# Layer 3 attention: weighted sums per batch on four column groups, the next group's chain in bank 0 and the outputs in bank 1

## The chip, the cores and the metric

One core of one Trainium2 chip runs the kernel. The metric is the device time of one execution in microseconds, as the median of several runs. The engines that matter are TensorE (PE in the profile, with its weight loads as PEld), VectorE (DVE), ScalarE (ACT) and GpSimd (POOL); each runs its own queue in order and waits on semaphores that the others raise.

## The reference

Eight layers act on x of shape 16 x 128 x 128 (batch, position, feature), each as `x = x + tanh(gate) * layer(layernorm(x))`. The change concerns the seventh, a 16-head attention of the normalised x over a context, with LoRA corrections that the kernel folds into its weights:

```python
Q = lora(q, Wq, bq, Aq, Bq)  # then split into 16 heads of 8
K = lora(k, Wk, bk, Ak, Bk)
V = lora(v, Wv, bv, Av, Bv)
scores = einsum('bhqd,bhkd->bhqk', Q, K) / sqrt(8)
scores = where(mask == 0, -1e9, scores)
attn = softmax(scores)
out = einsum('bhqk,bhkd->bhqd', attn, V)   # heads joined to 128 features
return einsum('btd,od->bto', out, Wo) + bo
```

## The kernel before

The 16 batches are taken in 4 groups of 4. Keys, queries and values of a group are one product each over 512 columns. The 16 heads of a batch are split into 4 sets of 4; a set m is a unit of work of 4 x 128 x 128 scores, and there are 64 of them. A step n takes two sets, 2n and 2n + 1; a group has 8 steps, a half of a group (two batches) has 4, and there are 32 steps with 3 more to drain. `i, at = divmod(n, 8)` gives group and place.

The path of a set: TensorE adds the mask and the scores into one of banks 4 to 7 (`scores`, L2007 the mask, L2012 the scores), two steps ahead of its use. VectorE takes the maxima (`maxima`, L1919). ScalarE takes four exponentials of 128 x 128 each (`exponentials`, L1865) into one of four buffers, and VectorE sums them (`sums`, L1924). TensorE transposes them into bank 2 or 3 (`turn_p`, L2021). The transposed set is copied to one of six buffers (`turned_p`), one set in four by VectorE (L1930), the others by ScalarE (L1873). TensorE then multiplies values by it (`weighted`, L2035). One call of `weighted` serves the two sets of a step, 8 products, each into 32 partitions of bank 1, so two column groups by turns. An fp32 product is two records of the trace, so a call is 16 records; a transpose is one record.

After the 8 sets of a half, VectorE takes the reciprocals of the sums (L1934). TensorE turns them (`turn_r`, L2042), ScalarE copies the result (`turned_r`, L1877), TensorE spreads it over the partitions (`spread_r`, L2047), ScalarE copies that (`spread_r`, L1881), VectorE multiplies bank 1 by it (`outputs`, L1939), TensorE projects with the bias (`project`, L2053 and L2056), and VectorE adds to x (`update`, L1948). Of these, the turned and spread reciprocals and the projection all lie in bank 0.

Bank 0 also serves the next group: the transposes of its normalised x (`turn_pe`, L307, copied by ScalarE at L313), queries (L1991, copied at L1856), values (L1995, copied by VectorE at L1915) and the keys of the group after it (L1987, copied at L1852). So waits keep the two chains apart in bank 0.

The order on each engine is written out by hand in one loop over n. On TensorE a step is, in order: the next group's transposes (at 3) or keys (at 7), `turn_p(n)`, `scores(n + 2)`, values (at 4), `spread_r` (n mod 4 = 1), `project` (n mod 4 = 2), `weighted(n - 2)`, queries (at 3), `turn_r` (n mod 4 = 0). `turn_p(n)` waits for the exponentials of its two sets and for the copies of the two sets before. On ScalarE a step is:

```python
exponentials(2 * n)          # waits for the maxima, and for turn_p four sets back
turned_p(2 * n - 2)
spread_r(half)               # n mod 4 = 2
exponentials(2 * n + 1)
turned_p(2 * n - 1)          # unless VectorE has it
turned_r(half)               # n mod 4 = 1
queries(i + 1)               # at 4
```

On VectorE it is the sums of both sets, the reciprocals at the end of a half, its copy, the maxima of the step two ahead, then values, `outputs` and `update` where they fall, and the statistics and application of the next group's layer norm at places 0 and 2.

Of the kernel before, what the change touches and what calls it, by code (L numbers as in the profile page):

```python
# [30 lines left out]
GB = 4  # L31
# [97 lines left out]
def build(nc, x_in, ctx_in, ctxT_in, cell_in, seq_in, imask_in, pack_in, out, layers=LAYERS):  # L129
    with ExitStack() as stack:  # L130
# [1643 lines left out]
        c_pT = work(6, 4, S)  # L1774
# [72 lines left out]
        def l3a_act(act, ended):  # L1847
# [21 lines left out]
            def turned_p(m):  # L1869
                act.wait_ge(l3a_pT_psum, m + 1)  # L1870
                if m >= 6:
                    act.wait_ge(l3a_av, m // 2 - 2)
                act.activation(c_pT[:, m % 6, :, :], by4(2 + m % 2), ACT.Copy).then_inc(l3a_pT_act, 1)  # L1873

            def turned_r(half):
                act.wait_ge(l3a_rT_psum, half + 1)
                act.activation(c_rT[:, half % 2, :], bank[0][0:32, 0:S], ACT.Copy).then_inc(l3a_rT, 1)  # L1877

            def spread_r(half):
                act.wait_ge(l3a_R_psum, half + 1)  # L1880
                act.activation(c_R[:, half % 2, :], bank[0][:, 0:256], ACT.Copy).then_inc(l3a_R, 1)  # L1881
# [5 lines left out]
            for n in range(NP + 3):  # L1887
                i, at = divmod(n, GP)
                half = n // HP - 1
                if at == 4 and i + 1 < NG:  # L1890
                    turned_act(act, L3A, i + 1)
# [6 lines left out]
                if n % HP == 2 and half >= 0:  # L1898
                    spread_r(half)
                if n < NP:  # L1900
                    exponentials(2 * n + 1)
                if 0 < n <= NP and not l3a_by_dve(2 * n - 1):
                    turned_p(2 * n - 1)
                if n % HP == 1 and half >= 0:
                    turned_r(half)
                if at == 4 and i + 1 < NG:
                    queries(i + 1)

        def l3a_dve(dve, ended):
# [16 lines left out]
            def turned_p(m):  # L1926
                dve.wait_ge(l3a_pT_psum, m + 1)
                if m >= 6:
                    dve.wait_ge(l3a_av, m // 2 - 2)
                dve.tensor_copy(c_pT[:, m % 6, :, :], by4(2 + m % 2)).then_inc(l3a_pT_dve, 1)  # L1930
# [5 lines left out]
            def outputs(half):  # L1936
                dve.wait_ge(l3a_R, half + 1)
                dve.wait_ge(l3a_av, HP * half + HP)
                dve.tensor_tensor(c_oT[:, half % 2, :], bank[1][:, 0:256], c_R[:, half % 2, :], ALU.mult).then_inc(l3a_oT, 1)  # L1939

            def update(half):
# [6 lines left out]
                last = dve.scalar_tensor_tensor(xs, bank[0][:, 0:256], tg[:, L3A:L3A + 1], xs, ALU.mult, ALU.add)  # L1948
# [10 lines left out]
            for n in range(NP + 3):  # L1959
# [12 lines left out]
                if at == 4 and i + 1 < NG:  # L1972
# [12 lines left out]
        def l3a_pe(pe):  # L1985
# [38 lines left out]
            def weighted(n):  # L2024

                half = n // HP
                l3a_copied(pe, 2 * n + 1)
                if n % GP == 0:
                    pe.wait_ge(l3a_v, n // GP + 1)
                if n % HP == 0 and half:  # L2030
                    pe.wait_ge(l3a_oT, half)
                for g in range(4):
                    for m in (2 * n, 2 * n + 1):
                        b, j = divmod(m % NQ, 4)
                        last = pe.matmul(bank[1][32 * j:32 * j + 32, b % 2 * S:(b % 2 + 1) * S],  # L2035
                                         c_v[:, m // NQ % 2, b * 4 + j, 32 * g:32 * g + 32], c_pT[:, m % 6, g, :],
                                         start=(g == 0), stop=(g == 3))
                last.then_inc(l3a_av, 1)

            def turn_r(half):  # L2040
                pe.wait_ge(l3a_r, half + 1)
                pe.transpose(bank[0][0:32, 0:S], c_r[:, half % 2, :], W("ident")).then_inc(l3a_rT_psum, 1)  # L2042

            def spread_r(half):
                pe.wait_ge(l3a_rT, half + 1)
                for b in range(2):
                    last = pe.matmul(bank[0][:, b * S:(b + 1) * S], W("l3_sel", b * S, S), c_rT[:, half % 2, :],  # L2047
# [3 lines left out]
            def project(half):  # L2051
                pe.wait_ge(l3a_oT, half + 1)
                pe.matmul(by4(0)[:, 0:2, :], onesb[0:96, :], c_bo[:, :].unsqueeze(1).to_broadcast([96, 2, 128]),  # L2053
                          start=True, stop=False)
                for b in range(2):
                    last = pe.matmul(by4(0)[:, b, :], c_oT[:, half % 2, b * S:(b + 1) * S], W("l3_WoT"),  # L2056
# [13 lines left out]
            for n in range(NP + 3):  # L2070
                i, at = divmod(n, GP)
                half = n // HP - 1
                if at == 3 and i + 1 < NG:
                    if i:
                        pe.wait_ge(x_updated, X0 + 4 * L3A + i)
                    else:
                        pe.wait_ge(l3a_q, 1)
                    turn_pe(pe, L3A, i + 1)
                if at == 7 and i + 2 < NG:
# [295 lines left out]
```

## Time and profile before

| | before |
|---|---|
| median of 3 runs | 883.96 us (882.48 to 884.61) |
| profiled execution | 883.91 us, span 881.8 us |
| TensorE busy | 660.9 us, 75% |
| TensorE weight loads busy | 433.6 us, 49% |
| VectorE busy | 541.8 us, 61% |
| ScalarE busy | 363.4 us, 41% |
| GpSimd busy | 173.4 us, 20% |
| granted TensorE clock, mean | 0.814 of full |

The span is the time from the first to the last instruction of the profiled execution; the rest of its 883.91 us lies around it. Busy shares are means over eight layers with different limits, so they say little about one of them. Layer 3 attention runs from its first scores at 695.33 us to the start of the last layer's transposes at 839.23 us, some 144 us. A timeline row gives the start from the begin of the span, the length from the first start to the last end of consecutive records of one kind, engine, line, operation, tiles and shapes, the count, and in brackets idle time of the engine just before with what ended it. A matmul's end is modelled and records overlap, so the cost of a block is the distance from its start to the next block's start.

### The profile page before, as it was taken

Reading aid. Unit: us, or ns where it says so; the run is one execution under the profiler, and the core shown is the slowest. Engines: PE = TensorE matmul, PEld = TensorE weight load, DVE = VectorE, ACT = ScalarE, POOL = GpSimd, SP = SyncE. Lnnn points to the kernel's source line nnn. Section 1 sums busy time; section 2 is a strip of 40 time slices with the busy share of each in tenths; the row PEclk is TensorE's granted clock in tenths of the full one; section 3 lists DMA queues with packets and bytes.
Section 4 is the critical chain, followed back from the end, with each engine's and each line's share of the span. In section 5 each row is a group of like instructions: output and inputs, shape, how many; then the busy total and the mean of one; then the engine's idle time right before and its main releaser. Section 6 shows DMA issues by size and latency. Waiting matters only on the chain.

```text
span 881.8 us, 11090 instructions
## 1 busy us (share of the span) xinstructions
PE 660.9 (75%) x3677; PEld 433.6 (49%) x3677; DVE 541.8 (61%) x1238; ACT 363.4 (41%) x861; POOL 173.4 (20%) x167
## 2 busy tenths in 40 slices
PE   3655920369947868766988878699988789999988
PEld 2543400347734333334867664465657355556655
DVE  4577588558966465542265555566665478688743
ACT  4121568501103433333233222355656566777611
POOL 1110700048703022034000100232223201100000
PEclk9875865579978687685555558799999999999999
DMA  9300000000000000000000000000000000000000
GB/s 348 135 0 1 0 0 0 0 1 1 1 0 1 0 0 0 0 0 1 0 0 0 1 0 1 0 2 1 1 1 2 0 2 1 1 1 1 2 12 36
DMA packets 2780, 12.26 MB, mean 14 GB/s; under 512 B 432, under 2 KB 560, under 8 KB 2608
## 3 DMA queue, kind: packets, MB, share of 16 engines
q1 hardware_dynamic: 2736, 11.69, 3.4%
q8 instruction: 25, 0.41, 0.2%
q14 instruction: 19, 0.16, 0.1%
HBM read 10.64 MB, written 1.05 MB: 13 GB/s over the span
## 4 chain that ended last, share of the span: by engine, by line
PE 44%; issue 25%; DVE 20%; POOL 4%; ACT 4%; DMA 1%; SPq 0%; DVEq 0%; POOLq 0%; ACTq 0%
PE bank L1643 4%; PE bank L1374 3%; PE bank L1389 3%; DVE xn L263 2%; PE bank L1734 2%; PE bank L878 2%; PE bank L1690 2%; PE bank L1723 2%; PE bank L1705 2%; PE bank L730 2%; PE bank L718 2%; PE bank L307 2%; PE bank L2012 2%; PE bank L1645 1%; POOL area L975 1%
## 5 line engine op out<-in xcount | busy, mean ns | idle before, releaser
L293 POOL TENSOR_TENSOR rstd<-var,minus_half 128x4 f32<-128x4 f32 x28 | 30.2, 1078 | 341.3 <-DVE var L246 341.3
L1865 ACT ACTIVATE area<-bank,area 128x128 f32<-128x128 f32 x256 | 74.1, 401 | 6.0 <-DVE area L1919 5.9
L1919 DVE TENSOR_REDUCE area<-bank 128x4 f32<-128x512 f32 x64 | 41.1, 685 | 32.1 <-PE bank L2012 32.1
L307 PE MATMUL bank<-pack,xn 128*128 128x128 f32 x112 | 23.4, 346 | 48.6 <-DVE xn L263 28.6
L730 PE MATMUL bank<-area 128*128 128x128 f32 x96 | 15.2, 336 | 54.7 <-DVE area L695 54.7
L1477 ACT ACTIVATE area<-bank,area 128x128 f32<-128x128 f32 x128 | 36.2, 375 | 29.0 <-DVE area L1560 29.0
L1630 POOL TENSOR_TENSOR area<-area 128x512 f32<-128x512 f32 x32 | 32.6, 1040 | 72.5 <-DVE area L1551 72.5
L307 PEld LDWEIGHTS bank<-pack,xn 128*128 128x128 f32 x112 | 15.9, 176 | 60.0 <-issue 29.2
L730 PEld LDWEIGHTS bank<-area 128*128 128x128 f32 x96 | 14.8, 249 | 55.7 <-DVE area L695 55.7
L975 POOL TENSOR_TENSOR area<-area 128x512 f32<-128x512 f32 x16 | 20.7, 1293 | 109.1 <-DVE area L1034 102.4
L2021 PE MATMUL bank<-pack,area 128*128 128x128 f32 x256 | 36.8, 281 | 5.8 <-ACT area L1873 5.0
L1924 DVE TENSOR_REDUCE area<-area 128x4 f32<-128x512 f32 x64 | 40.8, 679 | 0.3
L801 POOL TENSOR_TENSOR area<-ctx,k_rot 128x512 f32<-128x512 f32 x32 | 40.9, 1312 | 0.0
L1643 PE MATMUL bank<-xnT,pack 128*128 128x512 f32 x64 | 38.0, 699 | 3.8 <-DVE area L1526 2.6
L1526 DVE COPY area<-bank 128x512 f32<-128x512 f32 x24 | 16.5, 690 | 37.7 <-PE bank L1643 29.7
L928 ACT ACTIVATE area<-bank 128x512 f32<-128x512 f32 x32 | 19.1, 597 | 45.5 <-PE bank L1085 26.5
L1085 PE MATMUL bank<-pack,area 128*128 128x512 f32 x64 | 37.8, 674 | 0.0
L263 DVE TENSOR_SCALAR xn<-x_all,mean,rstd 128x128 f32<-128x128 f32 (+1 forms) x96 | 34.0, 455 | 5.9 <-POOL rstd L293 5.8
L878 PE MATMUL bank<-area,pack 128*128 128x512 f32 x64 | 32.7, 643 | 5.3 <-POOL area L801 5.3
L2012 PE MATMUL bank<-area 32*128 32x512 f32 x128 | 36.6, 649 | 0.0
L2021 PEld LDWEIGHTS bank<-pack,area 128*128 128x128 f32 x256 | 28.5, 142 | 15.8 <-ACT area L1865 9.7
L1034 DVE TENSOR_TENSOR area<-area 128x512 f32<-128x512 f32 x32 | 21.3, 690 | 23.2 <-POOL area L975 12.8
(323 smaller groups left out, 1618.8 us busy)
## 6 DMA issues: line engine op xcount, KB each, us to landing
pack<-in_pack SPq DMA_DIRECT2D x1, 4310.0 KB, 22.6
out<-x_all SPq DMA_DIRECT2D x4, 256.0 KB, 2.3
x_all<-in_x SPq DMA_DIRECT2D x1, 768.0 KB, 7.7
area<-in_cell SPq DMA_DIRECT2D x1, 768.0 KB, 9.1
area<-in_seq SPq DMA_DIRECT2D x1, 768.0 KB, 10.2
ctxT<-in_ctxT SPq DMA_DIRECT2D x1, 768.0 KB, 11.5
ctx<-in_ctx SPq DMA_DIRECT2D x1, 768.0 KB, 12.7
pack<-in_pack SPq DMA_DIRECT2D x1, 576.0 KB, 13.1
```

The costliest lines, as they stand in the source:

```text
L263: last = dve.tensor_scalar(xn[:, b, :], group(x_all, i, b, 1), mean[:, b:b + 1], rstd[:, b:b + 1], ALU.subtract, ALU.mult)
L307: last = pe.transpose(by4(0)[:, b, :], src[:, b, :], W("ident"))
L730: last = pe.matmul(by4(1 + k)[:, b, :], q[:, c, b * 128:b * 128 + 128], f_wT[:, 6 + c, :], start=(c == 0), stop=(c == C0 - 1))
L801: pool.tensor_tensor(r_kv[:, n, :].rearrange("p (d h e) -> p d h e", d=DH8, h=8), l1a_half(v, n, False), l1a_half(k, n, True), ALU.mult).t ...
L878: pe.matmul(bank[(i * NK + n) % 6][:, :], W("causalT"), r_kv[:, n, :], start=True, stop=True).then_inc(l1a_sum_psum, 1)
L1085: pe.matmul(bank[4 + m % 2][:, :], e_x1[:, b, :], W("l1_expertT", half * 512, 512), start=False, stop=True)\
L1643: last = pe.matmul(out, w, xnT[:, :, :], start=True, stop=True)
L1865: last = act.activation(c_p[:, m % 4, g, :], by4(4 + m % 4)[:, g, :], ACT.Exp, bias=c_nmax[:, m % 4, g:g + 1])
L1919: dve.tensor_reduce(c_nmax[:, m % 4, :], by4(4 + m % 4), AX_X, ALU.max, negate=True).then_inc(l3a_max, 1)
L1924: dve.tensor_reduce(c_sum[:, m // 8 % 2, at:at + 4], c_p[:, m % 4, :, :], AX_X, ALU.add).then_inc(l3a_sum, 1)
L2012: pe.matmul(by4(4 + m % 4), c_qT[rows, i % 2, b * S:(b + 1) * S], c_kpad[rows, i % 2, :, b * S:(b + 1) * S], start=False, stop=True).then_ ...
L2021: last = pe.transpose(by4(2 + m % 2)[:, g, :], c_p[:, m % 4, g, :], W("ident"))
```

## The change

The weighted sums of a half are two calls, one for each batch, in place of four, one for each step. A call takes four sets, 16 products in the order of all four column groups for each of the four head places (`for g`, `for j`). Calls stand in steps 3, 5, 7 and so on, at the place of the old calls. The transposed sets get eight buffers in place of six, and their reuse waits on whole calls.

Bank 1's first 256 columns hold the outputs as before. Its other 256 columns now hold the turned reciprocals, the spread reciprocals and the projection, which were in bank 0. A call for the first batch of a half waits for the update of the half before; a call for the second batch waits until ScalarE has copied the spread reciprocals of the same half (`l3a_R`). `turn_r` has no further wait.

Bank 0 is left to the next group's chain: transposes at place 4 (from 3), queries at 5 (from 3), values at 6 (from 4), keys at 7 as before; each waits for the copy of what was in the bank before it.

On ScalarE the copy of the turned reciprocals moves from the end of steps n mod 4 = 1 to the end of steps n mod 4 = 0. The copy of the spread reciprocals moves from between the two exponential blocks of n mod 4 = 2 to behind the second one of n mod 4 = 1. The copy of the next group's transposes moves to the end of place 4, that of the queries to the end of place 5. On VectorE the copy of the values moves from place 4 to 6.

```diff
--- before.py
+++ after.py
@@ -1771,7 +1771,7 @@
-        c_pT = work(6, 4, S)
+        c_pT = work(8, 4, S)
@@ -1868,17 +1868,17 @@
 
             def turned_p(m):
                 act.wait_ge(l3a_pT_psum, m + 1)
-                if m >= 6:
-                    act.wait_ge(l3a_av, m // 2 - 2)
-                act.activation(c_pT[:, m % 6, :, :], by4(2 + m % 2), ACT.Copy).then_inc(l3a_pT_act, 1)
+                if m >= 8:
+                    act.wait_ge(l3a_av, m // 4 - 1)
+                act.activation(c_pT[:, m % 8, :, :], by4(2 + m % 2), ACT.Copy).then_inc(l3a_pT_act, 1)
 
             def turned_r(half):
                 act.wait_ge(l3a_rT_psum, half + 1)
-                act.activation(c_rT[:, half % 2, :], bank[0][0:32, 0:S], ACT.Copy).then_inc(l3a_rT, 1)
+                act.activation(c_rT[:, half % 2, :], bank[1][0:32, 256:256 + S], ACT.Copy).then_inc(l3a_rT, 1)
 
             def spread_r(half):
                 act.wait_ge(l3a_R_psum, half + 1)
-                act.activation(c_R[:, half % 2, :], bank[0][:, 0:256], ACT.Copy).then_inc(l3a_R, 1)
+                act.activation(c_R[:, half % 2, :], bank[1][:, 256:512], ACT.Copy).then_inc(l3a_R, 1)
 
@@ -1887,23 +1887,23 @@
             for n in range(NP + 3):
                 i, at = divmod(n, GP)
                 half = n // HP - 1
-                if at == 4 and i + 1 < NG:
-                    turned_act(act, L3A, i + 1)
                 if at == 0 and 0 < i < NG - 1:
                     keys(i + 1)
                 if n < NP:
                     exponentials(2 * n)
                 if 0 < n <= NP:
                     turned_p(2 * n - 2)
-                if n % HP == 2 and half >= 0:
-                    spread_r(half)
                 if n < NP:
                     exponentials(2 * n + 1)
+                if n % HP == 1 and half >= 0:
+                    spread_r(half)
                 if 0 < n <= NP and not l3a_by_dve(2 * n - 1):
                     turned_p(2 * n - 1)
-                if n % HP == 1 and half >= 0:
+                if n % HP == 0 and half >= 0:
                     turned_r(half)
                 if at == 4 and i + 1 < NG:
+                    turned_act(act, L3A, i + 1)
+                if at == 5 and i + 1 < NG:
                     queries(i + 1)
 
         def l3a_dve(dve, ended):
...
@@ -1935,7 +1935,7 @@
 
             def outputs(half):
                 dve.wait_ge(l3a_R, half + 1)
-                dve.wait_ge(l3a_av, HP * half + HP)
+                dve.wait_ge(l3a_av, 2 * half + 2)
                 dve.tensor_tensor(c_oT[:, half % 2, :], bank[1][:, 0:256], c_R[:, half % 2, :], ALU.mult).then_inc(l3a_oT, 1)
 
             def update(half):
@@ -1945,7 +1945,7 @@
                 else:
                     dve.wait_ge(l3a_y, i + 1)
                 xs = group(x_all, i, half % 2 * 2, 2)
-                last = dve.scalar_tensor_tensor(xs, bank[0][:, 0:256], tg[:, L3A:L3A + 1], xs, ALU.mult, ALU.add)
+                last = dve.scalar_tensor_tensor(xs, bank[1][:, 256:512], tg[:, L3A:L3A + 1], xs, ALU.mult, ALU.add)
                 if half % 2 == 0:
                     last.then_inc(l3a_half, 1)
                     dve.wait_ge(l3a_half, i + 1)
@@ -1969,7 +1969,7 @@
                 if n + 2 < NP:
                     maxima(2 * n + 4)
                     maxima(2 * n + 5)
-                if at == 4 and i + 1 < NG:
+                if at == 6 and i + 1 < NG:
                     values(i + 1)
                 if n % HP == 1 and half >= 0:
                     outputs(half)
@@ -2021,39 +2021,42 @@
                         last = pe.transpose(by4(2 + m % 2)[:, g, :], c_p[:, m % 4, g, :], W("ident"))
                     last.then_inc(l3a_pT_psum, 1)
 
-            def weighted(n):
-
-                half = n // HP
-                l3a_copied(pe, 2 * n + 1)
-                if n % GP == 0:
-                    pe.wait_ge(l3a_v, n // GP + 1)
-                if n % HP == 0 and half:
-                    pe.wait_ge(l3a_oT, half)
+            def weighted(k):
+
+                half, b = divmod(k, 2)
+                l3a_copied(pe, 4 * k + 3)
+                if k % GB == 0:
+                    pe.wait_ge(l3a_v, k // GB + 1)
+                if b:
+                    pe.wait_ge(l3a_R, half + 1)
+                elif half % 2:
+                    pe.wait_ge(l3a_half, half // 2 + 1)
+                else:
+                    begun(pe, L3A, half // 2)
                 for g in range(4):
-                    for m in (2 * n, 2 * n + 1):
-                        b, j = divmod(m % NQ, 4)
-                        last = pe.matmul(bank[1][32 * j:32 * j + 32, b % 2 * S:(b % 2 + 1) * S],
-                                         c_v[:, m // NQ % 2, b * 4 + j, 32 * g:32 * g + 32], c_pT[:, m % 6, g, :],
-                                         start=(g == 0), stop=(g == 3))
+                    for j in range(4):
+                        last = pe.matmul(bank[1][32 * j:32 * j + 32, b * S:(b + 1) * S],
+                                         c_v[:, k // GB % 2, k % GB * 4 + j, 32 * g:32 * g + 32],
+                                         c_pT[:, (4 * k + j) % 8, g, :], start=(g == 0), stop=(g == 3))
                 last.then_inc(l3a_av, 1)
 
             def turn_r(half):
                 pe.wait_ge(l3a_r, half + 1)
-                pe.transpose(bank[0][0:32, 0:S], c_r[:, half % 2, :], W("ident")).then_inc(l3a_rT_psum, 1)
+                pe.transpose(bank[1][0:32, 256:256 + S], c_r[:, half % 2, :], W("ident")).then_inc(l3a_rT_psum, 1)
 
             def spread_r(half):
                 pe.wait_ge(l3a_rT, half + 1)
                 for b in range(2):
-                    last = pe.matmul(bank[0][:, b * S:(b + 1) * S], W("l3_sel", b * S, S), c_rT[:, half % 2, :],
+                    last = pe.matmul(bank[1][:, 256 + b * S:256 + (b + 1) * S], W("l3_sel", b * S, S), c_rT[:, half % 2, :],
                                      start=True, stop=True)
                 last.then_inc(l3a_R_psum, 1)
 
             def project(half):
                 pe.wait_ge(l3a_oT, half + 1)
-                pe.matmul(by4(0)[:, 0:2, :], onesb[0:96, :], c_bo[:, :].unsqueeze(1).to_broadcast([96, 2, 128]),
+                pe.matmul(by4(1)[:, 2:4, :], onesb[0:96, :], c_bo[:, :].unsqueeze(1).to_broadcast([96, 2, 128]),
                           start=True, stop=False)
                 for b in range(2):
-                    last = pe.matmul(by4(0)[:, b, :], c_oT[:, half % 2, b * S:(b + 1) * S], W("l3_WoT"),
+                    last = pe.matmul(by4(1)[:, 2 + b, :], c_oT[:, half % 2, b * S:(b + 1) * S], W("l3_WoT"),
                                      start=False, stop=(b == 1))
                 last.then_inc(y_ready if half % 2 else l3a_y, 1)
 
@@ -2070,44 +2073,33 @@
             for n in range(NP + 3):
                 i, at = divmod(n, GP)
                 half = n // HP - 1
-                if at == 3 and i + 1 < NG:
+                if at == 4 and i + 1 < NG:
                     if i:
-                        pe.wait_ge(x_updated, X0 + 4 * L3A + i)
+                        pe.wait_ge(l3a_k, i + 2)
                     else:
                         pe.wait_ge(l3a_q, 1)
                     turn_pe(pe, L3A, i + 1)
+                if at == 5 and i + 1 < NG:
+                    queries(i + 1)
                 if at == 7 and i + 2 < NG:
-                    pe.wait_ge(l3a_half, i + 1)
+                    pe.wait_ge(l3a_v, i + 2)
                     keys(i + 2)
                 if n < NP:
                     turn_p(n)
                 if n + 2 < NP:
                     scores(n + 2)
-                if at == 4 and i + 1 < NG:
+                if at == 6 and i + 1 < NG:
                     pe.wait_ge(l3a_q, i + 2)
                     values(i + 1)
                 if n % HP == 1 and half >= 0:
                     spread_r(half)
                 if n % HP == 2 and half >= 0:
                     project(half)
-                if 2 <= n < NP + 2:
-                    weighted(n - 2)
-                if at == 3 and i + 1 < NG:
-                    queries(i + 1)
+                if 3 <= n <= NP + 1 and n % 2:
+                    weighted(n // 2 - 1)
                 if n % HP == 0 and half >= 0:
-                    if half % 2:
-                        last = half // 2
-                        if last + 2 < NG:
-                            pe.wait_ge(l3a_k, last + 3)
-                        else:
-                            pe.wait_ge(l3a_half, last + 1)
-                    else:
-                        this = half // 2
-                        if this + 1 < NG:
-                            pe.wait_ge(l3a_v, this + 2)
-                        else:
-                            pe.wait_ge(x_updated, X0 + 4 * L3A + this)
                     turn_r(half)
+
 
 
         areas[0] = 0
```

## Rows read from the trace of the kernel before

**Rows 1.** Busy time of each engine (instructions) in two stretches, granted clock, DMA share, GB/s.
```profile
710.20:713.60 3.40, 2.56 (x14) 2.04 (x14) 2.33 (x6) 1.90 (x6) 0.00 (x0) 0.73 0.01 2
...
800.00:838.00 38.00, 35.86 (x343) 23.48 (x342) 30.07 (x62) 27.57 (x90) 1.01 (x1) 1.00 0.01 2
```

**Rows 2.** Timeline, TensorE, end of the stage: start, us, line, shapes, count [idle before].
```profile
806.44 1.09 PE L2021 MATMUL bank<-pack,area 128*128 128x128 f32 x8
...
809.95 0.29 PE L2042 MATMUL bank<-pack,area 128*32 128x128 f32 x1
...
810.07 1.04 PE L2021 MATMUL bank<-pack,area 128*128 128x128 f32 x8
...
810.95 0.59 PE L2007 MATMUL bank<-c_mask,identb 128*128 128x512 bf16 x2
...
811.47 0.70 PE L2012 MATMUL bank<-area 32*128 32x512 f32 x2
...
812.53 1.07 PE L2035 MATMUL bank<-area 128*32 128x128 f32 x16
...
814.77 0.63 PE L2021 MATMUL bank<-pack,area 128*128 128x128 f32 x4 [0.59 <-ACT area L1873]
...
815.76 1.13 PE L2012 MATMUL bank<-area 32*128 32x512 f32 x4
...
817.48 1.07 PE L2035 MATMUL bank<-area 128*32 128x128 f32 x16
...
818.48 1.09 PE L2021 MATMUL bank<-pack,area 128*128 128x128 f32 x8
...
821.99 1.09 PE L2021 MATMUL bank<-pack,area 128*128 128x128 f32 x8
...
834.94 0.29 PE L2042 MATMUL bank<-pack,area 128*32 128x128 f32 x1
...
839.23 0.63 PE L307 MATMUL bank<-pack,xn 128*128 128x128 f32 x4 [0.62 <-issue]
```

**Rows 3.** Timeline, ScalarE, the half that starts at 806.44.
```profile
810.27 0.27 ACT L1877 ACTIVATE area<-bank 32x128 f32<-32x128 f32 x1 [1.35 <-PE bank L2042]
...
810.45 1.09 ACT L1865 ACTIVATE area<-bank,area 128x128 f32<-128x128 f32 x4
...
812.73 0.38 ACT L1881 ACTIVATE area<-bank 128x256 f32<-128x256 f32 x1 [0.72 <-PE bank L2047]
...
813.01 1.13 ACT L1865 ACTIVATE area<-bank,area 128x128 f32<-128x128 f32 x4
...
814.01 0.62 ACT L1873 ACTIVATE area<-bank 128x512 f32<-128x512 f32 x1
...
814.48 1.18 ACT L1865 ACTIVATE area<-bank,area 128x128 f32<-128x128 f32 x4
```

**Rows 4.** Timeline, TensorE and ScalarE, steps 2 and 3 of the stage.
```profile
707.68 1.07 PE L2035 MATMUL bank<-area 128*32 128x128 f32 x16
...
707.82 1.17 ACT L1865 ACTIVATE area<-bank,area 128x128 f32<-128x128 f32 x4
...
711.04 0.63 PE L307 MATMUL bank<-pack,xn 128*128 128x128 f32 x4 [2.29 <-DVE xn L263]
...
711.50 1.66 PE L2021 MATMUL bank<-pack,area 128*128 128x128 f32 x8
...
715.59 1.07 PE L2035 MATMUL bank<-area 128*32 128x128 f32 x16
```

**Rows 5.** Timeline, TensorE, queries and values of a later group.
```profile
752.74 1.13 PE L1991 MATMUL bank<-xnT,pack 128*128 128x512 f32 x2
...
753.70 1.04 PE L2021 MATMUL bank<-pack,area 128*128 128x128 f32 x8
...
756.16 1.16 PE L1995 MATMUL bank<-pack,ctxT 128*128 128x128 f32 x8
...
757.25 1.07 PE L2035 MATMUL bank<-area 128*32 128x128 f32 x16
```

More of the change, by code:

```diff
@@ L1927, in turned_p @@
                 dve.wait_ge(l3a_pT_psum, m + 1)
-                if m >= 6:
-                    dve.wait_ge(l3a_av, m // 2 - 2)
-                dve.tensor_copy(c_pT[:, m % 6, :, :], by4(2 + m % 2)).then_inc(l3a_pT_dve, 1)
+                if m >= 8:
+                    dve.wait_ge(l3a_av, m // 4 - 1)
+                dve.tensor_copy(c_pT[:, m % 8, :, :], by4(2 + m % 2)).then_inc(l3a_pT_dve, 1)
             def inverse(half):
```

## The prediction

> **What bounds the kernel now.** I read the page first (TensorE is the busiest engine, and its line 2012 to 2035 groups sit in the last quarter), then the busy time by stretches, then the timeline of layer 3 attention engine by engine. In its last 38 us TensorE is busy 35.86 at a granted clock of 1.00, VectorE 30.07, ScalarE 27.57 [rows 1]. The reader should see that TensorE sets the pace there. I letter the steps of one half (two batches) by n mod 4: A is 0, B 1, C 2, D 3. In the undisturbed half A starts at 806.44 and the next A at 821.99, 15.55 us [rows 2]. Inside it TensorE goes from one block to the next without a pause, except in C, where the second half of the transposes waits 0.59 for ScalarE's copy [rows 2].
>
> The prices are start to start [rows 2]: transposes to mask 810.07 to 810.95, 0.88; mask to scores 0.52; scores to what follows 811.47 to 812.53, 1.06; so 2.46 for the three. A half block of transposes to the scores is 814.77 to 815.76, 0.99 (0.47 plus 0.52). Project is 817.48 - 815.76 - 1.06 = 0.66. A call of the weighted sums is 817.48 to 818.48, 1.00.
>
> The thing to notice on ScalarE: its copy of the turned reciprocals waits 1.35 for TensorE, and yet TensorE's next transposes start at 810.07, 0.12 after that transpose [rows 2, 3]. So ScalarE is a whole step ahead: the exponentials that step B turns were done before the copy. This lead is what keeps TensorE fed.
>
> **The change part by part.**
>
> *Weighted sums.* 32 calls of sixteen matmul records become 16 calls of 32. Sixteen records in two column groups take 1.07 and one record alone 0.29 [rows 2], so they start (1.07 - 0.29)/15 = 0.052 apart on average; four transposes, which use the whole array, take 0.63 (814.77), some 0.11 apart. The two column groups thus run side by side. With four I take 1.00 for a call of 32, the same number of rounds. The other end is no further overlap: 32 x 0.052 + 0.16 = 1.83 (0.16 is 1.00 less 16 x 0.052). Less than 1.00 I exclude, as the rounds per group stay as many. A and C lose a call each: 2.0 us of TensorE a half. The Trainium skill ("TensorE: Matmul & The Clock Gate", What overlaps and what doesn't) says that a weight load runs beside matmuls in flight only when its row group differs. All these use all rows, so by that rule column groups would gain nothing, and the call would be near the upper end. The spacing of 0.052 speaks against it for two groups; no row shows four.
>
> *ScalarE's two copies come a step earlier.* This is the costly part. The copy of the turned reciprocals moves from the end of B to the end of A, behind exponentials 2n and 2n+1 of that same step, and ahead of B's. But TensorE makes its input at the end of A, after A's transposes (which need A's exponentials) and the scores. The lead is gone: B's exponentials wait for TensorE, then TensorE waits for them. Likewise the copy of the spread reciprocals moves from C, between the two exponential blocks, to B, behind both, so that C's first block of exponentials now waits for B's scores.
>
> The new half, from s, the start of A's transposes [rows 2, 3]:
> - transpose of reciprocals at s + 2.46; ScalarE's copy 0.32 later (809.95 to 810.27), 2.78; B's first exponentials 0.18 later (810.45), 2.96. They last 1.09, so TensorE, free from 2.57, starts B near 4.2.
> - copy 1.00 after the exponentials (813.01 to 814.01), next exponentials 0.47 after the copy (814.48): 4.43, ending 1.18 later at 5.61. TensorE answers 0.14 later (814.01 + 0.62 to 814.77): second half of B's transposes 5.75, scores 6.74.
> - spread reciprocals: scores to copy 811.47 to 812.73, 1.26: 8.00. C's first exponentials 0.28 later, 8.28. TensorE's weighted call of B waits for the copy (0.38) and starts at 8.52; it ends by 9.52 beside ScalarE's work.
> - ScalarE: copy 9.28, exponentials 9.75, copy 10.75. TensorE's second half of C's transposes starts 0.76 after that copy began (814.01 to 814.77): 11.51; scores 12.50; project 13.56; D at 14.22.
> - D needs 2.46, then its weighted call 1.00: next A at s + 17.68.
>
> So a plain half goes from 15.55 to 17.68. Two calls go, 2.0, and C's stall, 814.77 - 812.53 - 1.00 - 0.47 = 0.77. In their place TensorE waits 1.6 before B, 1.1 inside B, 0.7 before B's weighted call and 1.5 inside C: 4.9 - 2.8 = 2.1.
>
> *The next group's chain.* Its transposes move from at 3 to at 4, queries from 3 to 5, values from 4 to 6, all in bank 0, so they don't wait for the update any more. What goes is the wait for the normalised rows (2.29 in the first group [rows 4]). In the second half of a group (s + ...): transposes 711.04 to 711.50, 0.46 [rows 4], and ScalarE's copy of them behind the reciprocals; that copy and the one of the queries have the shape of its 512-column copies, so 0.5 each (0.47 to 0.62 [rows 3]). B's exponentials move to 3.92, C's to 9.74 with the queries' copy; TensorE's second half of C is 12.97, its scores 13.96, values 15.02. Queries (752.74 to 753.70, 0.96) fit into the gap before B. Values cost 1.09 (756.16 to 757.25), keys 0.96 like the queries [rows 5]. Project 16.11, keys at 16.77 plus 0.3 for VectorE's copy of the values (0 to 0.6), D at 18.03, next A at s + 21.49; without keys (group 3 has none to prepare) 20.23.
>
> *The start.* In step 3 TensorE no longer turns the next group. Its transposes can begin at 707.68, where a weighted call stands now; the second half waits for exponentials that end at 707.82 + 1.17 [rows 4], so it starts at 709.13, scores 710.12, weighted 711.18, step 4 at 712.18. Now that point comes far later, as the next call of the weighted sums starts at 715.59 only.
>
> *The end.* In the last half no scores follow C and D: C's second half 11.51, project 11.98, D 12.64; D's second half waits for exponentials until 14.01 (10.75 + 0.47 + 1.00 + 0.47 + 1.18 + 0.14), weighted 14.48, reciprocals 15.48. From there to the last layer's first transposes it takes 839.23 - 834.94 = 4.29 now [rows 2]; the new wait for the spread adds 1.26 + 0.38 + 0.14 - 1.06 = 0.72. Together 20.49.
>
> *Costed at nothing:* two more turned buffers (waits that don't end last now), VectorE's later value copy and update (its 30.07 of 38 leave room), the new waits of D's weighted call for the update (project is 3.1 ahead of it). If VectorE were late there, D's call would slip by its update, some 0.5.
>
> **The sum.** 712.18 + 21.49 (steps 4 to 7) = 733.67; + 17.68 = 751.35; + 21.49 = 772.84; + 17.68 = 790.52; + 20.23 = 810.75; + 17.68 = 828.43; + 20.49 = 848.92. It is 839.23 now, so + 9.7.
>
> *The clock.* With pauses TensorE can lose its clock. The one drop in this stage, to a granted 0.73 over a stretch [rows 1], came after TensorE had sat idle 2.29; then transposes to weighted took 711.50 to 715.59, 4.09 instead of 2.46, a loss of 1.63 [rows 4], with its slow blocks near 1.2 GHz and the others at 2.4. The new half has 1.6 idle, 0.5 of work, 1.0 idle between A and B, alike. Bounds: none, or two such losses in each of eight halves, 26. I take three drops in all, 4.9: the gap is filled by the queries in every second half, and in the others the pauses are broken up.
>
> The profiled execution took 883.91 around a span of 881.8, within 0.1 of the median 883.96. 883.91 + 9.7 + 4.9 = 898.5.
>
> **Rivals.**
> 1. *Faster: ScalarE isn't held.* If it reached the turned copy some 2.5 us behind TensorE's need (were its exponentials a step further ahead), TensorE alone would count: 4 x 2.46 + 2.0 + 0.66 + 0.1 + 0.8 = 13.4 a plain half, with the next group's chain 16.9 (15.9 without keys). 712.18 + 2 x 16.9 + 15.9 + 3 x 13.4, and 15.2 for the last (821.99 to 839.23 less 2.0), is 817.3: 21.9 less, 862. For it: the lead of a step now. Against: the queue order, which puts the copy ahead of B's exponentials. It decides from the point where B's transposes start within 0.2 of the reciprocals' transpose.
> 2. *Four groups overlap no further,* 1.83 a call. B's call stays beside ScalarE; D's is on the path: 8 x 0.83 = 6.6, 905. The skill's rule above, if it held, would end here.
> 3. *The clock stays low in every half,* 26 instead of 4.9: 920.
> 4. *Balance:* the handshakes cost 1.2 less a half than I count, and the start's gain pays for the rest: 884. For it only that my latencies are sums of displayed gaps.
>
> **How the numbers follow.** Forecast (own range 890 to 907) 0.65, rival 1 0.12, rival 2 0.08, rival 3 0.10, rival 4 0.05. Below 886 lie rival 1 and part of rival 4, above 914 part of rival 3: the range is 886 to 914. A change under 0.3% (2.7 us) can't be told from none here. Faster: rival 1, 0.12, and a little of 4, 0.13; same 0.04; slower the rest, 0.83.
>
> **What would show it.** Right: a wait of ScalarE near 2 us before the turned copy and again before the spread copy, TensorE's transposes of B waiting on exponentials, a plain half of 17 to 18.5, 32 weighted records in about 1.2, step 4 starting near 712, and clock drops inside the stage. Wrong: plain halves under 15.5 with B's transposes directly behind the reciprocals (rival 1), or weighted calls near 2 us (rival 2).

## The result and the profile after

The changed kernel takes 901.06 us (median of 4 runs, 898.36 to 907.24), the kernel before 883.6 beside it; the ratio is 1.0222, 95% interval 1.0188 to 1.0256. The forecast was 898.5 (886 to 914). The profiled execution took 903.07 and is the one read here. From the page of its profile, the span and the row of busy times:

```profile
span 901.0 us, 11065 instructions
PE 662.6 (74%) x3677; PEld 429.5 (48%) x3677; DVE 543.5 (60%) x1238; ACT 362.5 (40%) x861; POOL 173.1 (19%) x167
```

The stage runs from its first transposes (n = 0) to the last layer's first. Its busy times, in the order TensorE, its weight loads, VectorE, ScalarE and GpSimd (instructions), then the granted clock, DMA share and GB/s; first before, then the changed kernel, with four of its stretches at a low clock and one at full clock:

```profile
698.40:839.20 140.80, 128.63 (x1074) 80.28 (x1074) 108.94 (x225) 99.53 (x324) 9.42 (x12) 0.99 0.01 1
```

```profile
694.70:856.70 162.00, 132.47 (x1075) 77.10 (x1075) 110.20 (x225) 98.53 (x324) 9.42 (x12) 0.87 0.00 1
721.50:728.40 6.90, 6.90 (x24) 4.39 (x23) 2.88 (x5) 2.23 (x8) 0.00 (x0) 0.51 0.00 0
738.60:752.30 13.70, 12.99 (x73) 7.80 (x72) 6.91 (x15) 7.67 (x26) 0.66 (x1) 0.50 0.00 1
752.30:783.00 30.70, 24.05 (x211) 13.45 (x208) 21.89 (x45) 17.78 (x59) 3.60 (x5) 1.00 0.01 2
783.00:789.80 6.80, 6.08 (x50) 3.94 (x49) 3.09 (x6) 4.31 (x16) 0.10 (x1) 0.50 0.00 0
841.00:847.80 6.80, 6.09 (x49) 3.39 (x47) 2.52 (x6) 3.68 (x13) 0.00 (x0) 0.50 0.00 0
```

The stage takes 162.0 us in place of 140.8 (to 839.23 [rows 2]), 21.2 more; the rest of the execution is 2.0 shorter. TensorE has as much busy time as before within 4 us, but the stage's mean clock is 0.87 (0.99 before), and 41 us of it lie in six stretches at the lower of the clock's two levels (1.2 GHz in place of 2.4): the four shown and two of 3.4 us.

The stretch 752.3 to 783.0 is at full clock, so its half with the next group's chain can be held against the forecast step by step. TensorE, timeline:

```profile
754.91 0.66 PE L307 MATMUL bank<-pack,xn 128*128 128x128 f32 x4
...
757.86 0.28 PE L2045 MATMUL bank<-pack,area 128*32 128x128 f32 x1
758.98 1.12 PE L1991 MATMUL bank<-xnT,pack 128*128 128x512 f32 x2 [0.83 <-ACT xnT L313]
760.54 0.63 PE L2021 MATMUL bank<-pack,area 128*128 128x128 f32 x4 [0.44 <-ACT area L1873]
761.45 0.66 PE L2021 MATMUL bank<-pack,area 128*128 128x128 f32 x4 [0.28 <-ACT area L1865]
...
764.25 1.08 PE L2038 MATMUL bank<-area 128*32 128x128 f32 x32 [0.66 <-ACT area L1881]
766.35 0.63 PE L2021 MATMUL bank<-pack,area 128*128 128x128 f32 x4 [1.01 <-ACT area L1873]
767.86 0.63 PE L2021 MATMUL bank<-pack,area 128*128 128x128 f32 x4 [0.89 <-ACT area L1873]
...
771.95 1.12 PE L1987 MATMUL bank<-ctxT,pack 128*128 128x512 f32 x2 [0.32 <-DVE area L1915]
772.91 1.04 PE L2021 MATMUL bank<-pack,area 128*128 128x128 f32 x8
...
776.38 1.23 PE L2021 MATMUL bank<-pack,area 128*128 128x128 f32 x8
...
781.23 0.63 PE L2021 MATMUL bank<-pack,area 128*128 128x128 f32 x4 [1.92 <-ACT area L1873]
782.15 0.66 PE L2021 MATMUL bank<-pack,area 128*128 128x128 f32 x4 [0.29 <-ACT area L1865]
```

With s = 0 at 754.91, the group's transposes: C's second half of transposes starts at 12.95 (forecast 12.97), keys at 17.04 after a wait of 0.32 for VectorE's copy (16.77 plus 0.3), D at 18.00 (18.03), the next A at 21.47 (21.49). Of the waits in brackets TensorE owes ScalarE 0.44 and 0.28 in B, 0.66 before the weighted call, 1.01 and 0.89 in C. The last two lines are B of the plain half that follows: without the queries to fill it, the wait before B is 1.92.

And ScalarE, in this half and in the plain half after it:

```profile
758.18 0.27 ACT L1877 ACTIVATE area<-bank 32x128 f32<-32x128 f32 x1 [4.33 <-PE bank L2045]
...
758.83 1.09 ACT L1865 ACTIVATE area<-bank,area 128x128 f32<-128x128 f32 x4
...
763.72 0.38 ACT L1881 ACTIVATE area<-bank 128x256 f32<-128x256 f32 x1 [2.33 <-PE bank L2050]
...
764.57 1.14 ACT L1865 ACTIVATE area<-bank,area 128x128 f32<-128x128 f32 x4
...
779.35 0.27 ACT L1877 ACTIVATE area<-bank 32x128 f32<-32x128 f32 x1 [2.51 <-PE bank L2045]
779.52 1.09 ACT L1865 ACTIVATE area<-bank,area 128x128 f32<-128x128 f32 x4
...
785.49 0.38 ACT L1881 ACTIVATE area<-bank 128x256 f32<-128x256 f32 x1 [3.40 <-PE bank L2050]
```

Before, the turned copy waited 1.35 and the spread copy 0.72 [rows 3]. Now, in these two halves, they wait 4.33 and 2.51, and 2.33 and 3.40 (the 3.40 reaches into a low stretch), and the exponentials that TensorE needs stand behind them: B's at 3.92 (forecast 3.92), C's at 9.66 (9.74).

### The profile page after: what moved, and what is told of

It is laid out like the page before. It is cut to its first block, busy times and chain, and to the rows that moved or that the text cites. A ratio compares the mean times of both kernels' runs of the same rounds, so it can differ in the third digit from the quotient of the medians.

```text
span 901.0 us, 11065 instructions
## 1 busy us (share of the span) xinstructions
PE 662.6 (74%) x3677; PEld 429.5 (48%) x3677; DVE 543.5 (60%) x1238; ACT 362.5 (40%) x861; POOL 173.1 (19%) x167
## 4 chain that ended last, share of the span: by engine, by line
PE 43%; issue 26%; DVE 20%; ACT 5%; POOL 4%; DMA 1%; SPq 0%; DVEq 0%; POOLq 0%; ACTq 0%
PE bank L1643 4%; PE bank L1374 3%; PE bank L1389 3%; PE bank L1734 2%; PE bank L1690 2%; PE bank L1723 2%; DVE xn L263 2%; PE bank L1705 2%; PE bank L730 2%; PE bank L2012 2%; PE bank L718 2%; PE bank L307 2%; ACT area L1865 2%; PE bank L2021 1%; PE bank L1645 1%
## 5 line engine op out<-in xcount | busy, mean ns | idle before, releaser
L2021 PE MATMUL bank<-pack,area 128*128 128x128 f32 x256 | 43.3, 307 | 20.3 <-ACT area L1873 16.8
L730 PE MATMUL bank<-area 128*128 128x128 f32 x96 | 14.9, 331 | 54.7 <-DVE area L695 54.7
L2021 PEld LDWEIGHTS bank<-pack,area 128*128 128x128 f32 x256 | 31.2, 155 | 35.7 <-ACT area L1865 30.2
L2012 PE MATMUL bank<-area 32*128 32x512 f32 x128 | 40.8, 717 | 0.0
```

The source lines that it names most:

```text
L730: last = pe.matmul(by4(1 + k)[:, b, :], q[:, c, b * 128:b * 128 + 128], f_wT[:, 6 + c, :], start=(c == 0), stop=(c == C0 - 1))
L2012: pe.matmul(by4(4 + m % 4), c_qT[rows, i % 2, b * S:(b + 1) * S], c_kpad[rows, i % 2, :, b * S:(b + 1) * S], start=False, stop=True).then_ ...
L2021: last = pe.transpose(by4(2 + m % 2)[:, g, :], c_p[:, m % 4, g, :], W("ident"))
```

## The experiments

Stage times are from each profile, first transposes to the last layer's first; "clock" is the mean granted clock over the stage.

| run | median us | ratio to before (95%) | stage | clock |
|---|---|---|---|---|
| before | 881.08 to 883.6 | | 140.8 | 0.99 |
| changed | 901.06 | 1.0222 (1.0188 to 1.0256) | 162.0 | 0.87 |
| e1_old_places | 864.14 | 0.9825 (0.9791 to 0.9859) | 122.0 | 1.00 |
| e5_spread_old | 885.29 | 1.0066 (1.0037 to 1.0095) | 144.9 | 0.94 |
| e6_turned_late | 878.27 | 0.9971 (0.9944 to 0.9997) | 138.2 | 0.96 |
| e9_before_early | 913.68 | 1.0380 (1.0346 to 1.0413) | 173.7 | 0.96 |
| e3_weighted_only | 881.52 | 1.0010 (0.9987 to 1.0033) | 140.9 | 0.95 |
| e2_filler | 898.38 | 1.0185 (1.0110 to 1.0261) | 157.5 | 0.96 |
| e4_pairs | 901.93 | 1.0242 (1.0188 to 1.0295) | 159.0 | 0.94 |
| e8_old_pairs | 869.31 | 0.9877 (0.9846 to 0.9908) | 127.4 | 1.00 |
| e10_one_group | 882.94 | 1.0014 (0.9987 to 1.0042) | 141.4 | 1.00 |
| e11_weighted_first | 864.10 | 0.9798 (0.9766 to 0.9830) | 121.5 | 1.00 |

### Is it the place of ScalarE's two copies? (e1, e9)

In the changed kernel, back to the old places:

```diff
                 if 0 < n <= NP:
                     turned_p(2 * n - 2)
+                if n % HP == 2 and half >= 0:
+                    spread_r(half)
                 if n < NP:
                     exponentials(2 * n + 1)
-                if n % HP == 1 and half >= 0:
-                    spread_r(half)
...
-                if n % HP == 0 and half >= 0:
+                if n % HP == 1 and half >= 0:
                     turned_r(half)
```

> The changed kernel, with ScalarE's two copies of the reciprocals put back to their places of before (turned at the end of steps n mod 4 = 1, spread between the two exponential blocks of n mod 4 = 2); everything else of the change stays. Theory (the loss is ScalarE's lost lead): B's transposes start within 0.2 us of the reciprocals' transpose again, a plain half is 13.4 us (4 x 2.46 + 2.0 + 0.66 + 0.1, and 0.8 for the wait of B's weighted call for the spread copy), a half with the next group's chain 16.9, and the kernel takes some 862 us (858 to 868), with no more than one clock drop in the stage. Rival (the new placement of banks and waits on TensorE costs by itself, or the clock): it stays above 884.

Measured 864.14, and a stage at full clock throughout. TensorE, a plain half of it:

```profile
761.75 0.28 PE L2045 MATMUL bank<-pack,area 128*32 128x128 f32 x1
761.87 1.04 PE L2021 MATMUL bank<-pack,area 128*128 128x128 f32 x8
...
765.05 1.08 PE L2038 MATMUL bank<-area 128*32 128x128 f32 x32 [0.66 <-ACT area L1881]
766.07 1.14 PE L2021 MATMUL bank<-pack,area 128*128 128x128 f32 x8
...
769.19 1.04 PE L2021 MATMUL bank<-pack,area 128*128 128x128 f32 x8
...
771.65 1.08 PE L2038 MATMUL bank<-area 128*32 128x128 f32 x32
772.66 0.66 PE L307 MATMUL bank<-pack,xn 128*128 128x128 f32 x4
```

B's transposes start 0.12 after the reciprocals again and run through unsplit; C's too, with no wait. Only the wait of 0.66 before B's call is left. The plain half of steps 24 to 27 takes 13.42 from A to A (forecast for an unheld ScalarE: 13.4). So everything else in the change gains 17 us, and the places of two copies of 0.27 and 0.38 us turn that into a loss of 17.

The other way round, the kernel of before with nothing but the two copies moved early (the same moves, the turned copy behind that of the queries at place 4):

> The kernel of before with only ScalarE's two copies moved early: the turned reciprocals to the end of steps n mod 4 = 0, the spread ones behind the second exponentials of n mod 4 = 1. Banks, weighted sums and the next group's chain as before. Theory (the loss is ScalarE's lost lead, whatever the banks): B and C wait as in the changed kernel, with four weighted calls on the path; a plain half goes from 15.55 to 19.7, and some 4 us a half over 7.5 halves, less the waits for the normalised rows that it hides, plus clock drops, give 905 to 922, 912 as the middle. Rival (the early copies hurt only beside the new waits in bank 1): 881 to 886.

Measured 913.68. ScalarE and TensorE, timeline:

```profile
787.04 0.27 ACT L1877 ACTIVATE area<-bank 32x128 f32<-32x128 f32 x1 [3.51 <-PE bank L2042]
...
792.12 0.38 ACT L1881 ACTIVATE area<-bank 128x256 f32<-128x256 f32 x1 [2.33 <-PE bank L2047]
```

```profile
788.92 0.63 PE L2021 MATMUL bank<-pack,area 128*128 128x128 f32 x4 [1.92 <-ACT area L1873]
...
794.16 0.63 PE L2021 MATMUL bank<-pack,area 128*128 128x128 f32 x4 [1.18 <-ACT area L1873]
795.68 0.63 PE L2021 MATMUL bank<-pack,area 128*128 128x128 f32 x4 [0.89 <-ACT area L1873]
```

The same waits before B and in C stand there without any change of banks or of the weighted sums; only the 0.66 before B's weighted call is missing, which is bank 1's. The rival that the copies hurt only beside bank 1's waits is out. The clock isn't the main part either: this stage is 32.9 us longer than that of before, with only four low stretches of 3.4 us in it.

### What does each of the two cost? (e5, e6)

e5 keeps the spread copy at its old place and the turned one early; e6 keeps the spread copy early and puts the turned one just ahead of it.

```diff
 e6:
-                if n % HP == 0 and half >= 0:
-                    turned_r(half)
...
                 if n % HP == 1 and half >= 0:
+                    turned_r(half)
                     spread_r(half)
```

> The changed kernel with only the copy of the spread reciprocals put back between the two exponential blocks of steps n mod 4 = 2; the copy of the turned ones stays at the end of n mod 4 = 0. Theory: C's first exponentials no longer wait for B's scores, so C's second half of transposes starts at s + 10.04 instead of 11.51 and a half is 1.5 us shorter: 7.5 x 1.5 = 11 off the changed kernel's 901, 890 (885 to 895). Rival (one of the two moves alone carries the whole loss, and it is this one): 865 to 870; (it is the other): 899 to 903.

> The changed kernel with the copy of the turned reciprocals moved from the end of steps n mod 4 = 0 to just ahead of the copy of the spread ones in n mod 4 = 1. Theory: B's exponentials run during A again, B's transposes follow the reciprocals' transpose at once, a plain half is 14.9 instead of 17.7: 7.5 x 2.8 = 21 off 901, and the clock drops that came with the wait before B go too: 876 (870 to 882). Rival as for the run before, with the roles changed: 899 to 903, or 865 to 870.

Measured 885.29 and 878.27. The plain half of steps 24 to 27, at full clock in both, takes 16.05 in e5 (1.5 under 17.68 was expected) and 14.95 in e6 (14.9). In e6, TensorE:

```profile
732.19 0.28 PE L2044 MATMUL bank<-pack,area 128*32 128x128 f32 x1
732.31 1.04 PE L2020 MATMUL bank<-pack,area 128*128 128x128 f32 x8
...
737.01 0.63 PE L2020 MATMUL bank<-pack,area 128*128 128x128 f32 x4 [0.44 <-ACT area L1873]
738.54 0.63 PE L2020 MATMUL bank<-pack,area 128*128 128x128 f32 x4 [0.90 <-ACT area L1873]
```

The wait before and inside B is gone and that in C (0.44, 0.90) is left. Both moves cost, the turned one more. Neither move alone carries the whole loss. The turned copy costs a plain half 2.6 (16.05 less 13.42; 2.8 by the forecast), the spread one 1.5 (14.95 less 13.42; 1.5), together 17.6, where both early take 17.9 to 18.05 (e2 below). The medians fell further than the halves say, by 16 and 23 us where 11 and 21 were expected. That fits the higher mean clock (0.94 and 0.96 in place of 0.87), but neither run tells the two apart.

### What is the rest worth? (e3, e4, e8, e10)

e3 is the kernel of before with the weighted sums alone changed (the hunk of `weighted`, eight buffers, and no wait for `l3a_R`, as the reciprocals stay in bank 0).

> The kernel of before with the weighted sums alone changed: one call a batch on four column groups in steps 3, 5, 7 and so on, eight buffers; banks, copies and the next group's chain stay as before. Theory: a call of 32 records takes 1.0, two calls of 1.0 go from each half, a half without the next group's chain goes from 15.55 to 13.5, and the halves that wait for the normalised rows give some of it back (1 us a group): 868 to 872 us. Rival (four column groups overlap no further than two, or the stage is bound elsewhere): 880 to 884.

Measured 881.52: no difference, though TensorE is busy 10 us less in the stage. The plain half of steps 24 to 27 does go from 15.55 to 13.42, as expected. The halves with the next group's chain don't. Waits in one group of e3, then in one of before:

```profile
PE bank L307 <- DVE xn L263: 2.8, 1, 2.8
PE bank L1987 <- DVE x_all L1948: 1.1, 1, 1.1
PE bank L2041 <- DVE area L1915: 0.9, 1, 0.9
```

```profile
PE bank L307 <- DVE xn L263: 1.4, 1, 1.4
```

TensorE arrives earlier and waits longer for the normalised rows, for the update before it may write keys to bank 0, and for the copy of the values. In the group shown a low stretch follows the 2.8 (the scores then take 2.08 instead of 1.13). The second and third group from A to A, in e3 and then in before, columns as in the result:

```profile
732.17:772.62 40.45, 34.54 (x281) 19.89 (x277) 27.73 (x58) 26.39 (x85) 3.91 (x6) 0.87 0.01 1
772.62:805.80 33.18, 28.38 (x278) 17.21 (x275) 27.36 (x58) 25.12 (x82) 1.01 (x1) 1.00 0.01 1
```

```profile
735.21:771.37 36.16, 33.52 (x279) 20.73 (x277) 27.84 (x58) 25.68 (x84) 3.71 (x6) 1.00 0.01 1
771.37:806.44 35.07, 32.54 (x277) 20.35 (x275) 27.82 (x58) 25.69 (x84) 1.23 (x2) 1.00 0.01 2
```

In the third group, where the clock stayed up, e3 kept 1.9 of the 4.0 us that four calls fewer save; the waits took the rest, 2.1 where my expectation had 1. In the second group the clock fell twice, after longer waits, and it is 4.3 us longer than in before, which eats what the third group and the end gain. So the calls alone don't do it: waits and clock both take their time back. With the bank freed as well their time is kept (e1). No run has the freed bank with the old calls, so its own share isn't shown.

e4 and e8 run a call's products on two column groups at a time, in the changed kernel and in e1; e10 is e1 with one group after the other.

```diff
 e8:
-                for g in range(4):
-                    for j in range(4):
-                        ...
+                for pair in range(2):
+                    for g in range(4):
+                        for j in (2 * pair, 2 * pair + 1):
 e10:
+                for j in range(4):
+                    for g in range(4):
```

> The changed kernel, with the 16 products of a weighted call in two column groups at a time (8 products of groups 0 and 1, then 8 of groups 2 and 3). Theory: a call takes 1.8 instead of 1.0; B's call lies beside ScalarE and costs nothing, D's is on the path: 8 x 0.83 = 6.6 more than the changed kernel's 901, some 907 (904 to 912). Rival (both calls on the path): 914. If TensorE's longer busy time keeps the clock up, the loss is smaller: 901 to 904.

> The changed kernel with both copies at their places of before and the weighted calls in two column groups at a time. Theory: TensorE is the bound there, so each of the 16 calls costs 0.83 more and nothing is beside it: 864 + 13 = 877 (873 to 880). Rival (the column groups are worth nothing, and all of the gain over the kernel of before comes from the waits in bank 0): 863 to 867.

> The changed kernel with both copies at their places of before, and the 16 products of a weighted call ordered one column group after the other (8 records of a group in a row). With two groups at a time the second pair's first record started 0.47 after the first pair's, beside it, when 10 of its 16 records had started, so TensorE takes up another group before the one ahead is through. Theory: the same happens here, each group starts some 0.3 after the one before, a call takes about 1.9 instead of 1.0: 864 + 16 x 0.9 = 878 (872 to 884). Rival (only neighbours in the order overlap): 32 x 0.11 = 3.5 a call, 864 + 40 = 904.

Measured 901.93, 869.31 and 882.94. One call each, of e1 above 1.08, then of e8, e10 and, from the trace of before, the two calls that stand together at its end:

```profile
774.32 1.54 PE L2039 MATMUL bank<-area 128*32 128x128 f32 x32
```

```profile
779.70 2.46 PE L2038 MATMUL bank<-area 128*32 128x128 f32 x32
```

```profile
833.46 1.54 PE L2035 MATMUL bank<-area 128*32 128x128 f32 x32
```

A call in pairs takes 1.54, not 1.83, so e8 loses 5.2 where I expected 13; one group after the other takes 2.46, and e10 loses 18.8 where I expected 14. Two pairs one after the other would take 2.0 (a call of before twice) and four groups 3.5 (32 records 0.11 apart), so TensorE takes up the next column groups before those ahead are through, but not far enough: the order by turns is worth 5 us against pairs and 19 against one by one, where TensorE is the bound. In e4, where it isn't, only D's call can cost, 8 x 0.46 (1.54 less 1.08) = 3.7, and nothing of it can be seen (901.93 against 901.06); its stage also lost less clock (0.94 against 0.87), as the third case of the expectation has it, and the run doesn't tell the two apart.

### How much is the clock? (e2)

Filler in the waits of B and C of the plain halves:

```diff
+            def fill(times):
+                for _ in range(times):
+                    pe.matmul(bank[0][:, :], identb[:, :], identb[:, :].unsqueeze(1).to_broadcast([128, 4, S]),
+                              start=True, stop=True)
```

> The changed kernel, with idle matmuls (bf16, 512 columns, into bank 0, never read) in the waits of B and C of the plain halves: 6 before B's transposes, 4 inside B, 5 inside C. They do no work of the layer. Theory: the waits are longer than the filler, so a plain half at full clock is 17.7 as forecast, and what the drops of the clock added there (by the profile 5.2 + 1.9 + 0.8 + 1.4 = 9.3 us over the forecast of its four plain halves) goes: 892 us (888 to 896). Rival (the plain halves are longer than forecast for another reason than the clock): 901 or more, as the filler only adds work.

Measured 898.38 with runs from 887.64 to 900.34: the expectation missed, and the interval overlaps the changed kernel's. By the profile the plain halves did nearly what the theory says (17.7): 734.89 to 752.94, 18.05 at full clock, where the changed kernel has 22.38 for the same half (732.53 to 754.91, with the low stretch of 738.6). But two halves with the next group's chain, where bank 0 left no room for filler, ran partly low, 23.67 and 22.76 from A's own transposes to the next A's, against 20.98 for the clean one above. The low time fell from 41 to some 13 us (mean clock 0.96 of 157.5) and the stage by 4.6: the four halves with filler are 6.9 shorter than in the changed kernel (4.3, 1.1, 0.5 and 1.0), and the half with group 3's chain is 2.35 longer. The 9.3 in the expectation was too much: it counts the next group's transposes, 0.49, into two of the halves, and without them it is 8.3. That pauses let the clock fall is thus shown for the plain halves; what the clock costs in the median isn't settled by this run.

What a low block costs is in the changed kernel's own trace, C of that half:

```profile
744.55 2.26 PE L2021 MATMUL bank<-pack,area 128*128 128x128 f32 x8
...
747.59 2.08 PE L2012 MATMUL bank<-area 32*128 32x512 f32 x4
```

Transposes 2.26 for 1.04 and scores 2.08 for 1.13: half the clock, twice the streaming.

### Can the last wait go? (e11)

In e1, weighted ahead of the spread in B, waiting for the turned copy:

```diff
                 if b:
-                    pe.wait_ge(l3a_R, half + 1)
+                    pe.wait_ge(l3a_rT, half + 1)
```

> The changed kernel with both copies at their places of before, and in steps n mod 4 = 1 the weighted call ahead of the reciprocals' spread; it waits for the copy of the turned reciprocals in place of the spread ones, and ScalarE copies the spread ones at the end of n mod 4 = 2. Theory: the wait of 0.66 before B's weighted call goes, the spread no longer runs beside the scores and costs 0.4: 0.3 less a half, 864 - 2 = 862 (859 to 865). Rival (VectorE's outputs, which now wait for the later copy, are late): 866 to 872.

Measured 864.10, the same as e1; the stage is 0.4 us shorter. The wait of 0.66 went, and the spread, no longer beside the scores, takes 0.64 to the next block.

## Why the prediction was right, and where it was off

**The lost lead.** Right, in mechanism and size: a half with the chain 21.47 for 21.49 forecast, a plain half 17.9 to 18.05 (e2) for 17.68. e1 takes the mechanism away and e9 makes it alone. One wait was put at the wrong place: B starts 4.85 after A, not "near 4.2", because its first transposes also wait for ScalarE's copy of the sets before (the wait of 1.92 names L1873), which stands behind the late exponentials. Its second half starts at 5.77 for 5.75, so the sum is not touched.

**The start.** Step 4 begins 13.71 after the stage's first transposes (694.66 to 708.37); 712.18 was forecast, 13.77 after the 698.41 of before.

**Weighted sums.** A call of 32 records takes 1.01 to the next block, forecast 1.00. The upper bound was wrong: 1.83 was taken from two groups' spacing, and "no row shows four" overlooked a row of before, the 1.54 of the two calls together at 833.46. It decided nothing here. The Trainium skill's rule ("TensorE: Matmul & The Clock Gate", What overlaps and what doesn't), by which weight loads run beside matmuls only in another row group, does not agree with these runs: all sixteen products use all rows, and a call's 32 weight loads, 0.11 us each by the trace of e1, start within 0.7 us and run beside its matmuls. What differs is the order of column groups: 1.08 by turns, 2.46 one group after the other.

**The next group's chain.** The wait of 2.29 for the normalised rows is gone, the 0.3 for the values' copy came as 0.32.

**The clock.** This is the term that was mis-sized. I took three drops of 1.63, 4.9. There were six low stretches of 3.4 to 13.7 us. Held against the same halves at full clock (the half with the chain above, e2's plain halves and its end; for group 3's chain the forecast of 20.23, as no run has it at full clock), the six halves that hold them are longer by 2.7, 4.3, 1.1, 0.7, 0.5 and 1.0, together 10.3 us. The waits make the other 10.9 of the 21.2, where 9.7 was forecast. So the failing step is "I take three drops": six came. At 1.7 each on average they are near the 1.63 of [rows 4], but they are uneven. The longest, 738.6 to 752.3, held through a whole C and alone cost 4.3; TensorE was busy for 12.99 of its 13.70 us, so why it lasted that long stays open.

That the median came within 2.6 us of the forecast is in part luck: the stage is 6.6 longer than forecast (162.0 for 155.4), but the rest of the execution is 2.0 shorter, and the median lies 2.0 under the profiled execution.

**Rivals.** 1 (ScalarE not held) gave 862; the changed kernel is not that case, but e1, which makes it so, took 864.14. 3 (low in every half, 920) was too much, 4 (balance) is out, and 2 is answered above.

## What to carry to other kernels

On an engine that runs its queue in order, a copy must stand behind the work that its producer's next step needs: ask of each wait moved earlier whether its producer still waits for something queued behind it. Here two copies of 0.3 us, placed one step early, cost a lead of a whole step on the engine that set the pace, 37 us over e1's 864; some 10 of them came by way of the clock, which fell after the waits. And a saving on the busiest engine is kept only where it doesn't run into the next wait: the fewer calls alone (e3) gave nothing, with the bank freed as well and the copies at their old places (e1) 17 us.

## What the runs showed of the hardware

- TensorE takes up matmuls of a later column group while those of earlier groups are still to run: 32 records take 1.08 by turns of four groups (e1), 1.54 in pairs (e8), 2.46 one group after the other (e10).
- In the changed kernel TensorE's clock fell to its lower level in six stretches of a stage with the pauses shown above; in e1, with the same work and none of the long pauses, it stayed at the higher one throughout, and in e2 in the plain halves, whose pauses were filled.
